# Adjacency loaded as bf16 by GpSimd instead of int32 by SyncE, masks moved behind the first normalisation, and a new order of the steps

## The diff under test

The adjacency is loaded by GpSimd with a cast to bf16 into the first half of `prob`, so that the normalised x in its second half no longer collides with it. The three masks are made from those 16-bit values and need not come before the first normalisation; what waits for them now is the first write of the scores (`pr`), and what the first normalisation waits for is the end of the slot's last attention product. The loads of graphs 0 to 2 are issued by GpSimd at the start, that of graph 3 after the convolution weights. The transposed penalty's DMA counts on another semaphore. All plans are new; the first lines of three are shown, and the other two and the preparations changed in the same manner (the step `g0` moved from 23.38 to 5.99, `hi0` from 22.93 to 5.31).

```diff
@@ plans @@
-STARTS = [0.000, 61.830, 123.660, 185.490, 247.320, 309.150, 370.980, 432.810, 494.640, 556.470, 618.300,
...
+STARTS = [0.000, 61.863, 123.726, 185.589, 247.452, 309.315, 371.178, 433.041, 494.904, 556.767, 618.630,
...
 DVE_PLAN = """
-    14.548:mk:0:0 15.441:mk:1:0 18.336:mk:2:0 18.478:st:0:0 18.479:av:0:0 18.480:st:0:1 20.265:av:0:1
-    22.131:nm:0:0 23.370:nm:0:1 25.004:lo:0:0 25.392:lo:0:1 31.903:qq:0:0 37.623:qq:0:1 43.116:pl:0:0
-    43.457:iv:0:0 49.450:qq:0:2 50.936:pl:0:1 52.408:qq:0:3 52.441:iv:0:1 58.252:pl:0:2 59.224:iv:0:2
...
+    2.897:st:0:0 2.898:av:0:0 4.525:st:0:1 4.848:av:0:1 4.999:nm:0:0 6.073:nm:0:1 7.359:lo:0:0 7.795:mk:0:0
+    8.389:lo:0:1 8.745:mk:1:0 13.684:mk:2:0 18.544:qq:0:0 25.486:qq:0:1 28.365:pl:0:0 29.265:qq:0:2
+    35.037:iv:0:0 35.275:pl:0:1 37.702:qq:0:3 40.291:iv:0:1 40.292:iv:0:2 43.498:pl:0:2 46.005:iv:0:3
...
 POOL_PLAN = """
-    20.927:rs:0:0 21.873:rs:0:1 29.827:wl:0:0 36.455:wl:0:1 37.021:wl:0:2 37.729:wl:0:3 52.458:ad:0:0
-    59.491:ad:0:1 64.866:ad:0:2 65.691:rs:1:0 67.757:ad:0:3 72.328:rs:1:1 75.113:wl:1:0 76.409:wl:1:1
-    89.827:wl:1:2 92.107:wl:1:3 107.319:rs:2:0 123.549:rs:2:1 186.100:ad:2:0 188.882:ad:2:1 189.000:ad:2:2
...
+    1.159:la:0:0 4.999:rs:0:0 5.954:rs:0:1 11.342:wl:0:0 12.833:wl:0:1 19.943:wl:0:2 21.748:wl:0:3
+    37.472:ad:0:0 45.012:ad:0:1 48.268:ad:0:2 51.102:rs:1:0 54.632:ad:0:3 58.212:rs:1:1 69.146:wl:1:0
+    69.611:wl:1:1 69.612:wl:1:2 69.613:wl:1:3 98.782:rs:2:0 107.864:rs:2:1 171.976:ad:2:0 173.382:ad:2:1
...
 SP_PLAN = """
-    0.000:la:0:0 18.478:lx:0:0 107.698:td:3:0 263.627:ou:3:0
...
+    0.000:lx:0:0 184.406:td:3:0 243.171:ou:3:0
...
@@ -170,8 +169,8 @@
         ps = [ctx.enter_context(nc.psum_tensor(f"ps_{s}", [P, 2, 512], F32)) for s in range(SLOTS)]
         assert T == 4 and K == 2 and D == 256 and N == 512 and B == len(STARTS)
 
-        def adj_raw(s):
-            return prob[s][:].bitcast(I32)
+        def adj_cast(s):
+            return prob[s][:, 0:2, :].bitcast(BF16).rearrange("p q (t j) -> p (q t) j", j=N)
 
         def normal(s, t):
             return prob[s][:, 2 + t // 2, (t % 2) * D:(t % 2 + 1) * D]
@@ -195,8 +194,8 @@
         w0_ready, w1_ready, w3_ready, wc_ready = [
             sem(name) for name in "w0_ready w1_ready w3_ready wc_ready".split()]
 
-        x_in, out_stored = sems("x_in out_stored")
-        adj_in, = sems("adj_in")
+        x_in, adj_in = sems("x_in adj_in")
+        out_stored, = sems("out_stored")
         masks_ready, = sems("masks_ready")
         stats_ready, mv_ready, xn_ready = sems("stats_ready mv_ready xn_ready")
         rs_ready, = sems("rs_ready")
@@ -231,10 +230,6 @@
 
         @block.sync
         def _(sp):
-            def load_adj(s, n):
-                sp.dma_start(adj_raw(s), adj[SLOTS * n + s].rearrange("(t p) j -> p t j", p=P))\
-                    .then_inc(adj_in[s], DMA)
-
             def load_x(s, n):
                 sp.dma_start(xs[s][:], x[SLOTS * n + s].rearrange("(t p) d -> p t d", p=P))\
                     .then_inc(x_in[s], DMA)
@@ -249,11 +244,9 @@
             load_x(0, 0)
             load_w(w0_raw, gat_w[0], w0_in)
             load_a(0, w0_in)
-            load_adj(0, 0)
             load_x(1, 0)
             load_w(w1_raw, gat_w[1], w1_in)
             load_a(1, w1_in)
-            load_adj(1, 0)
             load_w(w3_raw, gat_w[2], w3_in)
             load_a(2, w3_in)
             load_x(2, 0)
@@ -262,30 +255,24 @@
             for c in range(2):
                 sp.dma_start(bias[:, c, :], conv_bias[c].rearrange("(q d) -> q d", q=1).to_broadcast([P, D]))\
                     .then_inc(wc_in, DMA)
-            load_adj(2, 0)
             sp.wait_ge(w3_ready, 2)
             load_x(3, 0)
-            sp.wait_ge(wc_ready, 4)
-            load_adj(3, 0)
             for s, n, what, i, t in steps_of(SP_PLAN):
-                if what == "la" and n:
-                    sp.wait_ge(att_ps[s], 12 * n)
-                    load_adj(s, n)
-                elif what == "lx" and n:
-                    sp.wait_ge(out_stored[s], DMA * n)
+                if what == "lx" and n:
+                    sp.wait_ge(out_stored[s], DMA * 5 * n)
                     load_x(s, n)
                 elif what == "td":
                     sp.wait_ge(masks_ready[s], 3 * n + 1)
                     sp.wait_ge(q_ready[s], 12 * n + 8)
                     for q in range(T):
                         sp.dma_start_transpose(pen1[s][:, :, q * P:(q + 1) * P], pen0[s][:, q, :])\
-                            .then_inc(adj_in[s], DMA)
+                            .then_inc(out_stored[s], DMA)
                 elif what == "ou":
                     sp.wait_ge(x_ready[s], 16 * n + 16)
                     sp.dma_start(out[SLOTS * n + s].rearrange("(t p) d -> p t d", p=P), xs[s][:])\
                         .then_inc(out_stored[s], DMA)
             for s in range(SLOTS):
-                sp.wait_ge(out_stored[s], DMA * (B // SLOTS))
+                sp.wait_ge(out_stored[s], DMA * 5 * (B // SLOTS))
 
         @block.gpsimd
         def _(pool):
@@ -298,8 +285,17 @@
             pool.affine_select(out=ident[:], in_=ident[:], compare_op=ALU.not_equal, fill=1.0, base=0,
                                pattern=[[-1, P]], channel_multiplier=1).then_inc(consts, 1)
 
+            def load_adj(s, n):
+                pool.dma_start(adj_cast(s), adj[SLOTS * n + s].rearrange("(t p) j -> p t j", p=P))\
+                    .then_inc(adj_in[s], DMA)
+
+            for s in range(SLOTS - 1):
+                load_adj(s, 0)
             for s, n, what, i, t in steps_of(POOL_PLAN, POOL_PREPARE):
-                if what == "lo3":
+                if what == "la" and n:
+                    pool.wait_ge(att_ps[s], 12 * n)
+                    load_adj(s, n)
+                elif what == "lo3":
                     pool.wait_ge(hi_done, 3)
                     pool.tensor_tensor(wg_lo[2][:, :, 0:D], w3_raw, wg_hi[2][:, :, 0:D].bitcast(F32), ALU.subtract)\
                         .then_inc(w3_ready, 1)
@@ -308,6 +304,10 @@
                     pool.tensor_tensor(wc_lo[i // 2][:, :, (i % 2) * D:(i % 2 + 1) * D], wc_raw[i],
                                        wc_hi[i // 2][:, :, (i % 2) * D:(i % 2 + 1) * D].bitcast(F32), ALU.subtract)\
                         .then_inc(wc_ready, 1)
+                    if i == 3:
+
+                        pool.wait_ge(wc_ready, 4)
+                        load_adj(3, 0)
                 elif what == "rs":
                     two = slice(2 * t, 2 * t + 2)
                     pool.wait_ge(mv_ready[s], 8 * n + 2 * i + t + 1)
@@ -373,6 +373,9 @@
                     act.activation(edge[s][:, t, :], prob[s][:, t, :], ACT.Copy).then_inc(pt_ready[s], 1)
                 elif what == "pr":
                     act.wait_ge(other_ps[s], 3 * n + g + 1)
+                    if i == 0 and t == 0:
+
+                        act.wait_ge(masks_ready[s], 3 * n + 3)
                     act.activation(prob[s][:, t, :], ps[s][:, 0, :], ACT.Prelu, scale=1.0, alpha=SLOPE,
                                    bias=h[s][:, t, OWN:OWN + 1]).then_inc(leaky_ready[s], 1)
                 elif what == "ex":
@@ -449,14 +452,14 @@
                     dve.wait_ge(w3_in, 2 * DMA)
                     turned_vectors(2, w3_raw, 10).then_inc(w3_ready, 1)
                 elif what == "mk" and i == 0:
-                    dve.wait_ge(adj_in[s], DMA * (5 * n + 1))
-                    dve.tensor_scalar(pen0[s][:], adj_raw(s), 0.0, MASKED, ALU.is_le, ALU.mult)\
+                    dve.wait_ge(adj_in[s], DMA * (n + 1))
+                    dve.tensor_scalar(pen0[s][:], adj_cast(s), 0.0, MASKED, ALU.is_le, ALU.mult)\
                         .then_inc(masks_ready[s], 1)
                 elif what == "mk" and i == 1:
-                    dve.tensor_scalar(pen1[s][:], adj_raw(s), 0.0, MASKED, ALU.is_equal, ALU.mult)\
+                    dve.tensor_scalar(pen1[s][:], adj_cast(s), 0.0, MASKED, ALU.is_equal, ALU.mult)\
                         .then_inc(masks_ready[s], 1)
                 elif what == "mk" and i == 2:
-                    dve.tensor_scalar(edge[s][:], adj_raw(s), 1.0, None, ALU.is_equal).then_inc(masks_ready[s], 1)
+                    dve.tensor_scalar(edge[s][:], adj_cast(s), 1.0, None, ALU.is_equal).then_inc(masks_ready[s], 1)
                 elif what == "st":
                     if i == 0:
                         dve.wait_ge(x_in[s], DMA * (n + 1))
@@ -469,9 +472,9 @@
                     dve.bn_aggr(mean_var[s][:, 2 * t, :], stats[s][:, 2 * t, :])
                     dve.bn_aggr(mean_var[s][:, 2 * t + 1, :], stats[s][:, 2 * t + 1, :]).then_inc(mv_ready[s], 1)
                 elif what == "nm":
-                    if i == 0:
-
-                        dve.wait_ge(masks_ready[s], 3 * n + 3)
+                    if i == 0 and n:
+
+                        dve.wait_ge(att_ps[s], 12 * n)
                     elif i in (1, 2):
 
```

(72 more changed lines are left out.)

## The computation

```python
# x (32, 512, 256) float32; adj (32, 512, 512) int32, 0 or 1, symmetric, with a diagonal
h = maximum(layernorm(x), 0); x = x + L0(h, adj, W, a)
h = maximum(layernorm(x), 0); x = x + L1(h, adj, W, a)
h = maximum(layernorm(x), 0); x = x + L2(h, w_rel, w_root, b, adj)
h = maximum(layernorm(x), 0); x = x + L3(h, adj, W, a)

# L0 (L1 is alike without the relu, L3 takes the softmax over axis=1 and ends in elu)
Wh = h @ W
e = leaky_relu((Wh @ a[:F])[:, :, None] + (Wh @ a[F:])[:, None, :], 0.2)
att = softmax(where(adj > 0, e, -9e15), axis=2)
return relu(att @ Wh)

# L2: twice  out = elu(x @ w_root + b + ((mask.T @ x) / deg) @ w_rel[1]),  mask = (adj == 1)
```

## Baseline

| | before |
|---|---|
| median of 3 runs (lowest to highest) | 1866.23 us (1864.99 to 1866.72) |
| the profiled execution: own time, span | 1865.69 us, 1863.9 us |
| PE busy | 1775.7 us, 95% |
| DVE busy | 1702.8 us, 91% |
| ACT busy | 1543.2 us, 83% |
| POOL busy | 1045.1 us, 56% |
| granted TensorE clock, mean | 0.989 |
| adjacency loads, from issue to landing | 32 of 1024 KB, 5.2 us median |
| x loads | 32 of 512 KB, 3.7 us median |

### One profiled run, no edit

How to read it: one execution, slowest core, us unless ns; L and a number is a source line. 1 busy time by engine, 2 the same in 40 slices (tenths; PEclk the granted TensorE clock), 3 DMA queues, 4 the chain that set the end, 5 groups by cost and what they waited for, 6 DMA issues and landing times.

```text
span 1863.9 us, 39145 instructions
## 1 busy us (share of the span) xinstructions
PE 1775.7 (95%) x13188; PEld 1659.8 (89%) x13188; DVE 1702.8 (91%) x4800; ACT 1543.2 (83%) x3656; POOL 1045.1 (56%) x1425
## 2 busy tenths in 40 slices
PE   4889999999999999999999999999999999999984
PEld 3779999999999999999999998999999999999874
DVE  5789999999999999999999999999999999999873
ACT  4669888889888889988888988888988888988765
POOL 3335556665556665555666555666555665555545
PEclk9899999999999999999999999999999999999998
DMA  5000211211121211221120121121121111022000
GB/s 198 12 12 13 58 55 49 58 32 38 58 58 47 58 46 24 57 58 52 52 57 15 55 58 55 49 58 28 42 58 57 46 58 47 24 58 58 18 18 23
DMA packets 123141, 89.30 MB, mean 48 GB/s; under 512 B 71360, under 2 KB 106176, under 8 KB 122944
## 3 DMA queue, kind: packets, MB, share of 16 engines
q1 hardware_dynamic: 122944, 86.79, 16.4%
HBM read 53.22 MB, written 16.78 MB: 38 GB/s over the span
## 4 chain that ended last, share of the span: by engine, by line
ACT 31%; DVE 28%; PE 25%; POOL 6%; issue 5%; DMA 5%; SPq 0%; POOLq 0%; DVEq 0%; ACTq 0%
ACT prob L380 8%; DVE prob L480 7%; PE ps L549 7%; PE ps L551 6%; PE ps L550 6%; ACT prob L376 5%; DVE ht_lo L490 3%; ACT edge L373 2%; DMA out<-xs 2%; DVE prob L534 2%; ACT th L390 2%; DMA xs<-x 2%; ACT tp L390 2%; DVE prob L529 2%; POOL rstd L317 2%
## 5 line engine op out<-in xcount | busy, mean ns | idle before, releaser
L321 POOL TENSOR_TENSOR ht_lo<-h,ht_hi 128x256 fp32r<-128x256 f32 x384 | 343.9, 905 | 547.2 <-ACT ht_hi L363 543.2
L551 PE MATMUL ps<-ht_hi,pl 128*128 128x256 f32 x1536 | 433.3, 282 | 0.0
L380 ACT ACTIVATE prob<-prob,neg_max 128x512 f32<-128x512 f32 x384 | 285.0, 742 | 19.6 <-DVE neg_max L502 19.5
L502 DVE CUSTOM_DVE_ANT_0 prob<-prob,pen 128x512 f32<-128x512 f32 x384 | 276.7, 727 | 16.5 <-ACT prob L376 14.9
L551 PEld LDWEIGHTS ps<-ht_hi,pl 128*128 128x128 f32 x1536 | 291.5, 190 | 0.0
L376 ACT ACTIVATE prob<-ps,h 128x512 f32<-128x512 f32 x384 | 259.7, 695 | 3.4 <-PE ps L609 2.3
L480 DVE TENSOR_SCALAR prob<-xs,mean_var,rstd 128x256 f32<-128x256 f32 x512 | 252.6, 534 | 6.2 <-POOL rstd L317 4.0
L549 PE MATMUL ps<-wg_hi,ht_hi 128*128 128x258 f32 x768 | 232.2, 302 | 12.0 <-DVE ht_lo L490 10.7
L356 ACT ACTIVATE ht_hi<-ps 128x512 fp32r<-128x512 f32 x320 | 191.0, 597 | 38.5 <-PE ps L585 36.6
L585 PE MATMUL ps<-ident,prob 128*128 128x128 f32 x1280 | 191.1, 276 | 30.8 <-DVE prob L480 26.0
L550 PE MATMUL ps<-wg_lo,ht_hi 128*128 128x258 f32 x768 | 218.6, 285 | 0.0
(11 more groups left out here) (87 smaller groups left out, 5513.6 us busy)
## 6 DMA issues: line engine op xcount, KB each, us to landing
prob<-adj SPq DMA_DIRECT2D x32, 1024.0 KB, 5.2
xs<-x SPq DMA_DIRECT2D x32, 512.0 KB, 3.7
out<-xs SPq DMA_DIRECT2D x32, 512.0 KB, 3.9
pen<-pen SPq DMA_TRANSPOSE x128, 2.5
tprob<-L_gnn_a SPq DMA_DIRECT2D x2, 256.0 KB, 7.7
prob<-L_gnn_w_root SPq DMA_DIRECT2D x2, 256.0 KB, 8.1
prob<-L_gnn_w_rel SPq DMA_DIRECT2D x2, 256.0 KB, 7.4
tprob<-L_gnn_W SPq DMA_DIRECT2D x1, 256.0 KB, 4.0
```

The lines of the kernel that those rows point to most:

```text
L321: pool.tensor_tensor(ht_lo[s][:, t, :], h[s][:, t, 0:D], ht_hi[s][:, t, 0:D].bitcast(F32), ALU.subtract).then_inc(whl_ready[s], 1)
L380: act.activation(prob[s][:, t, :], prob[s][:, t, :], ACT.Exp, scale=-1.0, bias=neg_max[s][:, t:t + 1], accum_out=row_sum[s][:, t:t + 1])\
L502: dve.tensor_tensor_reduce(prob[s][:, t, :], prob[s][:, t, :], penalties[s][:, t, :], -1.0, -LOWEST, ALU.add, ALU.min, neg_max[s][:, t:t + ...
L551: mm = pe.matmul(acc, ll, rh, start=False, stop=(j == len(pairs) - 1))
```

## On the chip

The edit cost 8.6% of the run time.

| | before | after |
|---|---|---|
| median of 4 runs (lowest to highest) | 1865.63 us (1864.99 to 1866.72) | 2025.84 us (2024.88 to 2027.69) |
| span of the profiled execution | 1863.9 us | 2024.1 us |
| PE busy | 1775.7 us | 1831.9 us |
| DVE busy | 1702.8 us | 1709.4 us |
| mean granted TensorE clock | 0.989 | 0.954 |

The change makes the kernel slower: the ratio is 1.0859, 95% interval 1.084 to 1.0878, 160 us more.

A forecast was written before the change was run, and what follows sets the result against it. TensorE was taken to bound the long middle. A fill about 7.5 us shorter (9.5 less 2) and perhaps 1 us from the middle gave 1858 us, range 1846 to 1873.

The forecast's parts named there:

- TensorE sets the pace in the middle: Long middle: TensorE busy 198.45 of 200 us, so the change can give back at most 1.55 us in 200, 0.8%.
- the middle at 1 us gained: Long middle: perhaps 1 us off the run, beside the shorter fill.
- the loads' issue costs GpSimd little: Middle, GpSimd: issuing the loads costs little, since GpSimd is busy 123 of 200 us.
- the masks 1.2 us cheaper per graph: VectorE's masks: two with 16-bit results take half of 1.21 us, edge mask unchanged; about 38 us in all.
- nearly none of that shortens the middle: Middle: of VectorE's about 38 us saved on masks nearly none shortens it, VectorE standing just behind TensorE.
- the fill 7.5 us shorter: Beginning: products 9.5 us sooner, less 2 for work still awaiting the adjacency, moving the end one for one.
- The statistics came 9.5 us sooner: Beginning, VectorE: x asked for first lands after about 4 us, so statistics and transposes go some 9 us sooner.
- not at about 12: Beginning, TensorE: products start at about 12 instead of 21.50, after the first weight's rounding and VectorE's part.
- The first adjacency, taken to land no sooner than before: Beginning, GpSimd's queue: second half of low parts and softmax still wait for it, giving back 1 to 3 us.
- The rival named in advance: Casting load late or occupying GpSimd, or order idling TensorE 1% more in the middle: about 1876 us; slower 0.20.

## Looking back

### Why the prediction was wrong

The forecast was 1858 us, 0.4% faster; the kernel took 2025.84 us, 8.6% slower, far outside the stated range of 1846 to 1873 us.

**The main cause.** The new plan of SyncE's queue puts four DMA transposes between the store of a finished graph and the load of the next x into the same slot. The queue spends 5.2 us on their issue, so x is asked for 5.8 us after the store instead of 3.8 (2.8 were possible, since the store lands sooner now), and then, issued behind the adjacency load, takes 6.1 instead of 3.7 us to land. The statistics of x stand next in VectorE's list, and x was there only 12.2 us after the store's issue on the median, before 7.6. VectorE waited 139.0 us for x in all, before 3.0, and each graph took 61.2 us instead of 55.2 from store to store. With the transposes moved behind the x load and nothing else, the kernel took 1865.19 us: the whole 160 us went. With the transposes put in that place in the kernel before, that kernel went from 1866.32 to 1949.48 us. So the loss does not occur without this order, and in the kernel before the order alone costs 83 us, half of the loss, without a cast.

**The other half is a meeting of transfers.** The transposes ahead cost 161 us where the adjacency load goes out just ahead of x, and 103 us where it is loaded later and x lands in 3.9 us. It is not the transposes ahead that slow the transfer of x: in the kernel before with them put there, the adjacency has landed by the time x is issued, and x lands in 3.9 us. It is the adjacency load when it goes out first. In the changed kernel the transposes hold x back until 2.6 us after the adjacency's issue, and x takes 6.1 us. With the transposes behind, x goes out 0.4 us before the adjacency and lands in 3.9 us; in the 2 of 28 turns in which the adjacency was 1.4 to 1.8 us ahead, x took 6.1 and 5.5 us, with no transposes in front of it. Whether a load without a cast in the adjacency's place would do the same was not tried.

**How the lost time shows.** Against the kernel with the transposes behind, the span is 164 us longer. TensorE's idle time makes 114 us of it (192 less 78). The other 50 us are a longer busy time for the same number of matrix products: the granted clock is 0.954 on the mean instead of 0.985. One turn of the kernel after, as busy us by engine, clock, DMA share and GB/s:

```profile
756.00:760.00 4.00, 1.09 (x5) 1.12 (x6) 3.63 (x15) 0.00 (x0) 2.91 (x6) 0.53 0.00 0
...
760.00:764.00 4.00, 4.00 (x24) 4.00 (x24) 3.15 (x9) 2.69 (x6) 2.12 (x3) 0.61 0.00 0
764.00:768.00 4.00, 4.00 (x37) 4.00 (x36) 3.40 (x11) 3.85 (x10) 0.10 (x1) 1.00 0.00 0
```

TensorE has next to nothing to do up to 759, and the clock falls from full speed (2.4 GHz) to half of it (1.2 GHz) and stays there for some us of full work: 24 products begin in 4 us where 37 begin at full clock. Such a stretch at half clock goes with 24 of the 26 holes that the late x leaves between 190 and 1760 us; the one at 816 had none. With the transposes behind the x load there are 2, in the kernel before none. So this is a share of the same cause, as far as clock and holes go together.

**The steps of the prediction, one by one.**

- The prediction said that TensorE sets the pace in the middle, so that the change has only 1.55 of 200 us to give back there, and put the middle at 1 us gained. As a bound on the gain this is right. The step that failed is that it was also read as safety: the middle lost 6.0 us for each graph. TensorE could stay full only because x came in time. In the kernel before, x asked for at 753.16 lands at about 756.9 and its statistics start at 756.97, right after the last of three masks of 1.2 us. The loop from store over load to statistics had no slack: with the transposes put into it there, x came 2.4 us later and each graph took 3.1 us longer.
- It said that the loads' issue costs GpSimd little: right, 26 us for 32 issues. The queue that mattered was SyncE's, on which it has no term. The diff shows its line, `184.406:td` beside `0.000:lx` with a period of 61.863: 184.406 less two periods is 60.68, which is 1.18 ahead of the next `lx`. The forecast did not lay the plan's times over one period.
- It made the masks 1.2 us cheaper per graph: the size was about right, 1.1 us (1245 + 1211 ns became 683 + 675, and the edge mask went from 1.21 to 1.23 us). The Trainium skill, "VectorE: DVE Perf Modes", section "What auto-detection actually checks", ties the highest mode to 16-bit elements in both source and destination in SBUF; the two kinds of masks here agree with it. It also said that nearly none of that shortens the middle. VectorE's busy time did not fall at all (1702.8 to 1709.4 us): the masks gave back 34 us, and three steps with unchanged work took 40 more (the softmax step went from 727 to 785 ns on the mean). Why they did was not examined.
- It made the fill 7.5 us shorter: nearly right in size. The statistics came 9.5 us sooner, as forecast, but the first product started at 15.50 and not at about 12: in TensorE's list the transposes of the next weights stand ahead of it, and they began only at 14.73, after 2.03 us of waiting for a load. The first adjacency, taken to land no sooner than before, let the first mask start only at 14.01 (before 10.57). The first product came 6.0 us sooner than before and the first graph's store 6.5 us (196.35 to 189.89 us). The term was lost in the kernel after, but not in the one with the transposes moved behind the x load: its stores are spaced by 55.0 us, before 55.2, and its 29th was 8.9 us ahead (1738.21 against 1747.06). Its profiled execution ends only 3.9 us ahead (1860.0 against 1863.9), so about 5 us go in the last graphs, and the median of its runs is only 1 us below that of the kernel before (1865.19 against 1866.32). Why the drain is longer was not examined.
- The rival named in advance, a late casting load or an order that leaves TensorE idle 1% more in the middle, at 1876 us: near in kind, wrong in which load is late, and far too small. TensorE's idle share in the middle went from 0.8% to 7.9%.

### What to carry to other kernels

When steps are ordered by a periodic plan, reduce every entry of a DMA queue to one period and read the queue as the list that it becomes; whatever stands between a store and the load that reuses its buffer is in the loop, and each transpose was 1.3 us of issue here. Before a tuned loop is called bound by its fullest engine, look at what that engine's suppliers wait for: where x arrived 0.1 us ahead of its use, making it 2.4 us later cost 3.1 us of every turn. A changed plan is a change of its own, to be tried apart from the load that it comes with.

### What the runs showed of the hardware

A VectorE instruction that only reads and writes SBUF can last nearly as long as GpSimd runs instructions without a gap: a normalisation of 128x256 with a median of 410 ns had a longest time of 3193 ns, during four GpSimd subtractions of 0.7 us each. This came 27 times in the kernel with the adjacency loaded later and the transposes behind the x load. The Trainium skill, "GPSIMD Engine Reference", section "Specifications", says that GpSimd's SBUF interfaces are shared with VectorE and contended by instructions in a two-port mode or with two SBUF inputs. The trace agrees in that the two engines' instructions coincide in this way; in which mode the normalisation ran, it does not show. The hold spans almost the whole row of four.

DMA transposes of one 128x512 bf16 strip occupied the issuing queue for 1.3 us each, before and after, where a plain load of 512 KB took 0.37 us to issue. Behind four of them the next load's own issue took 0.58 us at 810.48, 0.59 on the median.
